# Larger early loads, the value weight split on two engines, and one weight's ternary steps moved within the softmax loop

### What is the reference?

```python
# per core: x is 1024 x 256
qkv = einsum('bsd,fd->bsf', x, W) + b;  q, k, v = split(qkv, 3)
attn = softmax(einsum('bik,bjk->bij', q, k) / 256, axis=1)   # over the queries i
x = layernorm(x + einsum('bij,bjk->bik', attn, v))
ternary(w) = clip(round(w / max(mean|w|, 1e-8)), -1, 1)
h = gelu(x @ ternary(W1).T + b1)                             # W1: 1024 x 256
x = layernorm(x + h @ ternary(W2).T + b2)                    # W2: 256 x 1024
```

### What does the change do?

The two chunks of m's weights become one load with 4112 bytes a partition; the first half of x (transposed) and the value weight become one of 6144, and the second half of x one of 4096. The value weight's high part moves from ScalarE to VectorE, its low part from VectorE to GpSimd in two pieces. Value tiles 0 and 1 are made in turns (both high parts, then the bias products, then the low parts). W1's sign moves from ahead of the softmax loop to its tile 0, where W2's stood; W2's moves to tile 5; W1's sum, total, thresholds and first three ternary quarters move to tiles 1 and 3 to 5. Two more warm-up products are made.

```diff
@@ loads, on the sync engine
-            for f in range(DC):
-                sp.dma_start(wqk[:, f, :], w_qk[f, :, :]).then_inc(wqk_loaded[f], 16)
-            load_piece(0)
-            sp.dma_start(wv_raw[:], w_v).then_inc(wv_loaded, 16)
-            load_piece(1)
-            load_piece(2)
+            sp.dma_start(wqk[:].rearrange("p c n -> p (c n)"), w_qk).then_inc(wqk_loaded, 16)
+            sp.dma_start(xwv_raw, x_wv).then_inc(xwv_loaded, 16)
+            sp.dma_start(p_f[:, 0, :], x_t).then_inc(xt_loaded, 16)
@@ TensorE
+                pe.wait_ge(wqk_loaded, 16)
                 for f in range(DC):
-                    pe.wait_ge(wqk_loaded[f], 16)
...
                 keep_busy(UNTIL_VALUES)
+
+            def bias_terms():
+
                 for c in range(DC):
                     last = products(ps_bias[:, c, :], [(wq[:, f, c * P:(c + 1) * P], bq_bk[:, f, :])
...
-                elif j == TPH:
-
-                    pe.wait_ge(scale_set, W1 + 1)
...
+                    if j == TILES - 2:
+                        pe.wait_ge(scale_set, W1 + 1)
...
+            def values_low_w(j):
+
                 if j == 0:
-                    pe.wait_ge(wv_lo_set, 1)
                     pe.wait_ge(wb_lo_set, 1)
...
+                for k in range(DC):
+                    if j == 0:
+                        pe.wait_ge(wv_lo_set, k + 1)
+                    last = nc.tensor.matmul(ps_v[j], xt_hi[:, k, tile_of(j)], wv_lo[:, k, :], start=False,
+                                            stop=k == DC - 1)
+                last.then_inc(v_psum, 1)
...
             setup()
-            values(0); values(1)
+            values_high(0); values_high(1)
+            bias_terms()
+            values_low_x(0); values_low_x(1)
+            values_low_w(0); values_low_w(1)
             g_unit(0); g_unit(1)
             values(2); values(3)
             scores(0)
-            totals(W1); scores(1)
+            scores(1)
             values(4); g_unit(2); scores(2)
             g_unit(3); values(5); scores(3)
-            scores(4)
+            totals(W1); scores(4)
@@ ScalarE
                 xt_high(0)
-                act.wait_ge(wv_loaded, 16)
-                nc.scalar.activation(wv_hi[:, :, 0:D], wv_raw[:], ACT.Copy).then_inc(wv_hi_set, 1)
...
             sums(W1, range(PARTS))
-            sign(W1)
             for j in range(TILES):
...
                 p_high(j)
                 if j == 0:
+                    sign(W1)
+                elif j == PARTS + 1:
                     sign(W2)
                 elif j <= PARTS:
                     sums(W2, [j - 1])
@@ VectorE
+                dve.wait_ge(xwv_loaded, 16)
+                nc.vector.tensor_copy(wv_hi[:, :, 0:D], wv_raw).then_inc(wv_hi_set, 1)
                 xt_low(0)
-                dve.wait_ge(bv_psum, 1)
-                nc.vector.tensor_copy(v_bias[:, 0:D], ps_bv).then_inc(bv_set, 1)
-                dve.wait_ge(wv_hi_set, 1)
-                nc.vector.tensor_tensor(wv_lo[:, :, 0:D], wv_raw[:], wv_hi[:, :, 0:D].bitcast(F32),
-                                        ALU.subtract).then_inc(wv_lo_set, 1)
...
                 xt_low(1)
+                dve.wait_ge(bv_psum, 1)
+                nc.vector.tensor_copy(v_bias[:, 0:D], ps_bv).then_inc(bv_set, 1)
...
-            abs_sums(W1)
             for j in range(TILES):
...
-                if j == 0:
-                    thresholds(W1)
-                    ternary(W1, 0)
+                if j == 1:
+                    abs_sums(W1)
...
                 if j == 1:
                     take_values(4)
-                    ternary(W1, 1)
                     g_low(2)
                 if j == 2:
                     g_low(3)
                     take_values(5)
-                    ternary(W1, 2)
+                if j == 3:
+                    thresholds(W1)
+                if j in (3, 4, 5):
+                    ternary(W1, j - 3)
@@ GpSimd
             pool.wait_ge(const_set, CONSTS)
+            pool.wait_ge(wv_hi_set, 1)
+            for k in range(DC):
+                nc.gpsimd.tensor_tensor(wv_lo[:, k, 0:D], wv_raw[:, k, :], wv_hi[:, k, 0:D].bitcast(F32),
+                                        ALU.subtract).then_inc(wv_lo_set, 1)
             for j in range(TILES):
                 v_low(j)
...
-WARM_UP = 6
+WARM_UP = 8
```

More of the change, by code:

```diff
@@ L19, with postln_block_kernel @@
 W1, W2 = 0, 1
-def postln_block_kernel(nc, x, x_t, w_qk, w_v, v_row, cols, w1_t, w2_t, out):
+def postln_block_kernel(nc, x, x_wv, x_t, w_qk, v_row, cols, w1_t, w2_t, out):
     S, D = x.shape
@@ L87, in xt_raw @@
             a, b = PIECES[n]
-            return p_f[:].rearrange("p h n -> p (h n)")[:, DC * a:DC * b].rearrange("p (c n) -> p c n", c=DC)
+            block = xwv_raw[:, 0:DC * HALF] if b <= HALF else p_f[:, 0, :]
+            return block.rearrange("p (c n) -> p c n", c=DC)[:, :, a % HALF:a % HALF + b - a]
         h_f = p_f[:].rearrange("p a (c n) -> p (a c) n", n=HALF)
@@ L98, in postln_block_kernel @@
             wqk = sb_early("wqk", [P, DC, 2 * D + 2])
-            wv_raw = sb_early("wv_raw", [P, DC, D])
             tern_raw = sb_early("tern_raw", [P, 2, D * FF // P])
             v_f = sb_early("v_f", [P, TILES, DV])
+        xwv_raw = abs_w[:, W2, 0:DC * (HALF + D)]
+        wv_raw = xwv_raw[:, DC * HALF:].rearrange("p (c d) -> p c d", c=DC)
         wq, bq_bk, wk = wqk[:, :, 0:D], wqk[:, :, D:D + 2], wqk[:, :, D + 2:]
@@ L139, in postln_block_kernel @@
         ps_h = [psum[:, UP[u % len(UP)], :] for u in range(U)]
-        wqk_loaded = [sem(f"wqk_loaded{f}") for f in range(DC)]
-        wv_loaded, bv_loaded, cols_loaded = sem("wv_loaded"), sem("bv_loaded"), sem("cols_loaded")
+        wqk_loaded, xwv_loaded, bv_loaded, cols_loaded = sem("wqk_loaded"), sem("xwv_loaded"), sem("bv_loaded"), sem("cols_loaded")
+        xt_loaded = sem("xt_loaded")
         bv_psum, bv_set = sem("bv_psum"), sem("bv_set")
-        xt_loaded = [sem(f"xt_loaded{n}") for n in range(len(PIECES))]
         tern_loaded = [sem("w1_loaded"), sem("w2_loaded")]
@@ L247, in setup, with tile_of, values_high @@
                 products(ps_dot, [(ones[:], dot_sum[:])]).then_inc(dot_psum, 1)
-            def values(j):
-                rows_j = slice(j * P, (j + 1) * P)
+            def tile_of(j):
+                return slice(j * P, (j + 1) * P)
+            def values_high(j):
                 pe.wait_ge(xt_hi_set, pieces_for((j + 1) * P))
@@ L260, in values, with values_low_x @@
                     pe.wait_ge(dot_set, 1)
-                elif j == TPH:
-                    pe.wait_ge(scale_set, W1 + 1)
                 elif j > TPH:
                     pe.wait_ge(g_lo_set, min(DC + j - TPH, NH * DC))
+                    if j == TILES - 2:
+                        pe.wait_ge(scale_set, W1 + 1)
                     if j == TILES - 1:
                         pe.wait_ge(v_taken, j - 1)
-                products(ps_v[j], [(xt_hi[:, k, rows_j], wv_hi[:, k, :]) for k in range(DC)], stop=False)
+                products(ps_v[j], [(xt_hi[:, k, tile_of(j)], wv_hi[:, k, :]) for k in range(DC)], stop=False)
+            def values_low_x(j):
                 pe.wait_ge(xt_lo_set, pieces_for((j + 1) * P))
-                products(ps_v[j], [(xt_lo[:, k, rows_j], wv_hi[:, k, :]) for k in range(DC)], start=False, stop=False)
+                products(ps_v[j], [(xt_lo[:, k, tile_of(j)], wv_hi[:, k, :]) for k in range(DC)], start=False, stop=False)
+            def values_low_w(j):
                 if j == 0:
-                    pe.wait_ge(wv_lo_set, 1)
                     pe.wait_ge(wb_lo_set, 1)
-                products(ps_v[j], [(xt_hi[:, k, rows_j], wv_lo[:, k, :]) for k in range(DC)],
-                         start=False).then_inc(v_psum, 1)
+                for k in range(DC):
[4 more added lines that the diff above has]
+                last.then_inc(v_psum, 1)
+            def values(j):
+                values_high(j)
+                values_low_x(j)
+                values_low_w(j)
             def g_unit(u):
@@ L317, in totals @@
                 pe.wait_ge(abs_summed, n + 1)
-                pe.wait_ge(v_taken, [1, 7][n])
+                if n == W1:
+                    pe.wait_ge(g_lo_set, NH * DC)
+                else:
+                    pe.wait_ge(v_taken, TILES - 1)
                 products(ps_sums, [(ones[:], part_sum[:, n, :])]).then_inc(abs_psum, 1)
@@ L439, in xt_high @@
                 a, b = PIECES[n]
-                act.wait_ge(xt_loaded[n], 16)
+                if PIECES[n][1] <= HALF:
+                    act.wait_ge(xwv_loaded, 16)
+                else:
+                    act.wait_ge(xt_loaded, 16)
                 nc.scalar.activation(xt_hi[:, :, a:b], xt_raw(n), ACT.Copy).then_inc(xt_hi_set, 1)
@@ L585, in setup @@
                 nc.vector.memset(v_bias[:, D + 1:DV], 0.0).then_inc(const_set, 1)
-                for f in range(DC):
-                    dve.wait_ge(wqk_loaded[f], 16)
+                dve.wait_ge(wqk_loaded, 16)
```

(13 more changed lines are left out.)

### Where does the old version spend its time?

How to read it: one execution, slowest core, us unless ns; L and a number is a source line. 1 busy time by engine, 2 the same in 40 slices (tenths; PEclk the granted TensorE clock), 3 DMA queues, 4 the chain that set the end, 5 groups by cost and what they waited for, 6 DMA issues and landing times.

```text
span 105.2 us, 1608 instructions; the slowest of 8 cores (104.1 to 105.2 us)
## 1 busy us (share of the span) xinstructions
PE 96.9 (92%) x546; PEld 83.8 (80%) x546; DVE 79.9 (76%) x168; ACT 59.9 (57%) x101; POOL 37.2 (35%) x80
## 2 busy tenths in 40 slices
PE   5998999999999999999599999999999999999900
PEld 5877878888888888888388898888888988999900
DVE  0127972887999999997999688796999767876650
ACT  4026579599993997959602442409898448822000
POOL 0000000014522432553806922993291280523440
PEclk9999999999999999999999999999999999999997
DMA  2789999700000000000000000000000000102022
GB/s 50 210 250 318 335 304 213 297 0 0 0 3 0 0 0 3 6 0 0 0 0 0 3 0 6 0 0 0 0 0 0 0 6 31 69 3 100 0 102 97
DMA packets 2314, 6.33 MB, mean 60 GB/s; under 512 B 257, under 2 KB 642, under 8 KB 2050
## 3 DMA queue, kind: packets, MB, share of 16 engines
q1 hardware_dynamic: 2304, 6.23, 19.3%
q10 hardware_dynamic: 2, 0.00, 0.0%
HBM read 5.18 MB, written 1.05 MB: 59 GB/s over the span
## 4 chain that ended last, share of the span: by engine, by line
PE 57%; DVE 20%; ACT 10%; POOL 4%; issue 3%; DMA 3%; POOLq 1%; ACTq 0%; DVEq 0%
PE psum L215 37%; PE psum L349 8%; DVE s_max L651 7%; ACT p_f L478 5%; PE psum L348 4%; DVE p_lo L668 4%; DMA wqk<-in_w_qk 3%; DVE s_bias L659 3%; PE psum L234 2%; DVE g_lo L626 2%; ACT p_hi L483 2%; POOL v_hl L817 2%; PE psum L371 2%; POOL v_scaled L813 1%; ACT g_hi L471 1%
## 5 line engine op out<-in xcount | busy, mean ns | idle before, releaser
L349 PE MATMUL psum<-v_hl,p_hi 128*128 128x512 f32 x56 | 20.2, 397 | 0.0
L348 PE MATMUL psum<-v_hl,p_lo 128*128 128x256 f32 x56 | 15.9, 283 | 1.5 <-POOL v_hl L817 1.5
L493 ACT ACTIVATE x<-x,shift,rstd 128x256 f32<-128x256 f32 x10 | 6.0, 600 | 18.3 <-POOL shift L831 18.3
L813 POOL TENSOR_TENSOR v_scaled<-v_f,p_rsum 128x256 f32<-128x256 f32 x8 | 6.9, 860 | 26.9 <-DVE p_rsum L664 26.5
L215 PE MATMUL psum<-xt_hi,g_lo 128*128 128x512 f32 x32 | 12.7, 398 | 0.2 <-DVE g_lo L626 0.2
L215 PE MATMUL psum<-xt_hi,g_hi 128*128 128x512 f32 x32 | 12.5, 391 | 0.0
L215 PE MATMUL psum<-xt_lo,g_hi 128*128 128x512 f32 x32 | 12.5, 391 | 0.0
L348 PEld LDWEIGHTS psum<-v_hl,p_lo 128*128 128x128 f32 x56 | 10.6, 189 | 2.2 <-issue 1.8
L349 PEld LDWEIGHTS psum<-v_hl,p_hi 128*128 128x128 f32 x56 | 10.5, 188 | 2.1
L478 ACT ACTIVATE p_f<-psum,s_bias 128x1024 f32<-128x1024 f32 x8 | 8.9, 1114 | 5.3 <-DVE s_bias L659 5.2
L824 POOL TENSOR_TENSOR var_eps<-mean_var,eps 128x1 f32<-128x1 f32 x16 | 3.8, 239 | 21.5 <-DVE mean_var L695 21.5
(11 more groups left out here) (97 smaller groups left out, 230.5 us busy)
## 6 DMA issues: line engine op xcount, KB each, us to landing
tern_raw<-in_w_t SPq DMA_DIRECT2D x2, 1024.0 KB, 11.9
x<-in_x SPq DMA_DIRECT2D x2, 512.0 KB, 15.0
out<-x SPq DMA_DIRECT2D x3, 256.0 KB, 2.5
wqk<-in_w_qk SPq DMA_DIRECT2D x2, 257.0 KB, 3.3
p_f<-in_x_t SPq DMA_DIRECT2D x2, 256.0 KB, 6.0
p_f<-in_x_t SPq DMA_DIRECT2D x1, 512.0 KB, 8.2
wv_raw<-in_w_v SPq DMA_DIRECT2D x1, 256.0 KB, 6.5
out<-x SPq DMA_DIRECT2D x2, 128.0 KB, 2.0
```

What stands on the lines that cost most here:

```text
L348: nc.tensor.matmul(*low, start=False, stop=False)
L349: last = nc.tensor.matmul(*high, start=False, stop=j == TILES - 1)
L813: nc.gpsimd.tensor_tensor(v_scaled[:], v_f[:, j, 0:D], p_rsum[:, j:j + 1].broadcast_to([P, D]), ALU.mult).then_inc(v_scaled_set, 1)
```

### How long did it take before?

| quantity | value |
|---|---|
| time, median of 3 | 107.25 us |
| profiled execution: time / span of its slowest core | 107.03 us / 105.2 us |
| span of the 8 cores | 104.1 to 105.2 us |
| busy: PE / DVE / ACT / POOL | 96.9 / 79.9 / 59.9 / 37.2 us |
| chain that ended last: PE / DVE / ACT / POOL | 57% / 20% / 10% / 4% |
| loads: m's weights, 2 of 257 KB, to landing | 3.3 us |
| loads: x pieces, 2 of 256 KB / 1 of 512 KB | 6.0 / 8.2 us |
| load: value weight, 256 KB | 6.5 us |

### Faster or slower?

The kernel now needs 3.9% more time.

The changed kernel takes 111.98 us (median of six; the shortest execution 111.11 us) against 107.23 us. The ratio is 1.0387, with a 95% interval of 1.0328 to 1.0446: slower by about 4.2 us, which makes some 111.4 us. The profiled execution took 111.41 us; its slowest core, core 0, has a span of 109.6 us, the others 106.8 to 109.0 us (before: 104.1 to 105.2 us).

The account below looks back on a forecast made before the run. The prediction took the VectorE-filled softmax loop, from about 19 to 48 us, to decide the kernel's end. It summed 107.25 - 0.3 (front) + 1.5 (loop) = 108.45, say 108.4 us, range 107.0 to 109.4.

Parts of the forecast that it names:

- I give the front 0 to 0.5 us: Loads and start before the softmax loop: first value product starts earlier than 9.36 us, gaining 0 to 0.5, say 0.3 us.
- the wait for both chunks of the weights: Front, TensorE: the weight product at 4.06 us now waits for both chunks together; no separate size given.
- The bias products that it saw move out of the hole: Front, TensorE: bias products move from the idle hole before the first value product to behind the first high parts; unpriced.
- The part on GpSimd: Front: the second part of the value weight's split, now on GpSimd, can be late as well; no separate size.
- The loop: Softmax loop on VectorE: ternary parts in tiles 3 to 5 add about 2.5 us, 1.0 us removed, 1.5 us lost.
- taking them out gained little: Early loop tiles, VectorE: removing the first two ternary parts, ahead of waits of 0.37 and 0.72 us, gains nothing.
- the moved sign: Softmax loop, ScalarE: a 1.90 us sign formerly before the loop enters it and hides behind the delayed VectorE.
- The strongest way to the other side: Front and loop: first scores 1.5 us or more earlier, VectorE finds room in tiles 3 to 5; 106.6 us; faster 0.22.

### Why was the prediction right in direction and wrong in size?

The prediction was 108.4 us, with a range of 107.0 to 109.4 us; the kernel takes 111.98 us (some 111.4 us by the ratio of 1.0387).

**The main cause: the front is late.** In the profiles the row maximum of the first softmax tile, with which the loop begins, comes at 21.92 us on the slowest core after the change and at 18.75 us before. That is 3.17 of the 4.4 us by which the slowest core's span grew. It has two parts.

- *The larger loads are waited for as a whole.* Before, the first matmuls on the weights began with the first half's landing, at 3.78 to 4.21 us. With one load of 514 KB they began at 4.29 to 6.17 us; that one load put into the kernel before made the same spread, 4.22 to 6.54 us. The joined load of x and the value weight is late as well: ScalarE's first work on x came at 6.16 to 7.28 us before and at 7.73 to 9.38 us after. With the weights again in two loads, and the warm-up again of six products, TensorE idled up to 2.89 us for it and the kernel took 114.68 us.
- *TensorE runs at half speed around its idle time.* On three cores, with 0.6 to 1.3 us of idle time ahead of it, the weight product took 3.69 to 3.81 us (2.01 us on three others; before, 2.14 to 3.55 us). On the three that took 2.01 us TensorE then idled 0.7 to 1.0 us for x, and the granted clock fell to 0.50, 1.2 in place of 2.4 GHz, by the first key products; before, no core had such a stretch. The two cores that had neither began their loop at 18.90 and 19.00 us, the six others at 20.46 to 21.92 us. With five more warm-up products, which keep TensorE busy until about 6 us, the weight product took 1.91 to 2.01 us on all cores, no core had the half clock, and the latest first row maximum came at 20.51 us. So about 1.4 us of the late front is this speed, by the traces; by the times it is not settled (109.84 to 110.96 us, ratio 1.0304, with an interval of 1.0099 to 1.0509). Nor is it which idle time the half speed goes with: the slowest core idled 1.02 us ahead of its weight product and took 2.01 us for it. The Trainium skill says, in TensorE: Matmul & The Clock Gate, Part 1, under "What's actually happening", that the engine's default state is throttled and that activity releases it; the 3.69 and 2.01 us for the same eight matmuls fit that.

**The step that failed: "I give the front 0 to 0.5 us" of gain.** It took the 0.51 us that TensorE had idled ahead of its first value product as the most that could change there, and held that the change lets that product start earlier than 9.36 us; on the slowest core it started at 10.06 us, since x landed later. It named the wait for both chunks of the weights and gave it no price, and it counted idle time of TensorE only once. The sign of this term was wrong: 3.17 us lost in place of 0.3 us gained; with this and the measured 1.25 us for the loop, its sum would be 111.7 us. The bias products that it saw move out of the hole mattered too: with the loads and the warm-up of before and all else changed, two cores idled 1.24 and 1.45 us in that hole and ran at half clock behind it, though the other six began their loop at 18.68 to 19.29 us. The part on GpSimd, named as a danger, was none on the slowest core: it ended at 11.74 us, and the products that need it began at 12.25 us behind other work.

**The loop: right, and sized well.** Predicted were 1.5 us lost, since the ternary parts stood in VectorE's waits before and stand on its path now. Measured is 34.21 us from the first row maximum to the last value split, against 32.95 to 32.99 us on seven of the eight cores before: 1.25 us. Of the 1.52 us of the two ternary parts that had stood ahead of waits, 1.20 us came back as longer waits (1.17 and 1.12 us, where they were 0.37 and 0.72 us), so taking them out gained little, as predicted. The same move alone in the kernel before made 34.5 us; VectorE's part without the signs of ScalarE made 34.43 to 35.42 us. So the ternary work is enough for it, and the moved sign adds nothing that shows, as predicted.

**What the loop costs beside that was not foreseen.** The move alone made the kernel 3.0 us slower (110.22 us), twice the longer loop. TensorE waits not only for the last value split, as before (1.20 to 1.47 us), but for the last two (0.38 and 1.40 us); on two of the eight cores its clock falls to one half behind that, and what follows the last split takes 54.9 in place of 53.4 us there. With products of ones in that wait, no core of the profile had the half clock behind it, and two of three executions took 108.94 and 109.0 us. That the idle time brings the fall is supported by this and not proven: the other six cores, and all eight of the changed kernel's profile, had the same waits and kept the full clock.

**How the 4.2 us divide is read from the traces, and stays open by the times.** In the profile of the changed kernel all tails are 53.2 to 53.7 us, so there the move costs only its 1.25 us and the front the rest. By the times, the move alone gives a ratio of 1.029 and the rest of the change without it 1.015, with an interval of 0.994 to 1.036, so with the 1.0387 of the whole they may add up or not; all of the change except the larger loads and the longer warm-up gives 1.0235 (1.0099 to 1.0371). A core pays for the half clock in the front, or behind the loop, or not at all, and the slowest of eight is timed.

**The strongest way to the other side did not come.** The larger loads were to bring the first scores 1.5 us forward; no core's first row maximum came before 18.90 us, where all came by 18.91 us before.

Ruled out: the loads of W1, W2 and what follows them, issued 1.4 us sooner than before, as the reason for the late weights. Held back until the first weights had landed, they left the spread at 4.24 to 6.36 us and the ratio at 1.0355.

### What carries over to other kernels?

Before joining small first loads into a large one, ask what may start on the first part of them: the whole is available only when its last piece lands, and the latest of eight cores counts. Idle time of TensorE may have to be counted twice, as the wait and as the half-speed stretch that can follow it; light products in a hole can earn their place. Work that fills the waits of a busy engine is nearly free there and was not free where the engine had no waits, so look for the row with the idle time behind each operation before moving it.

### What did the runs show of the hardware?

One load of 514 KB lands at very different times on two neighbouring cores. The first use of the weights, VectorE's, comes in the changed kernel at 5.84 and 4.43 us on cores 0 and 1, at 4.72 and 6.15 us on 2 and 3, at 4.70 and 5.38 us on 4 and 5, and at 4.27 and 5.83 us on 6 and 7: in each pair one early and one late. (In the kernel before with one such load cores 6 and 7 were both late, 6.00 and 5.94 us.) With two loads of 257 KB it came at 4.44 to 4.95 us on all eight cores in the profile of the kernel before, and at 4.34 to 5.80 us in that of the changed kernel with the loads of before. So two loads don't always land much sooner as a whole; but TensorE began on the first of them by 4.34 us on every core there. The Trainium skill, HBM Reference, Specifications (TRN2), says that the two cores of a pair share the bandwidth of their memory, which would fit one core of each pair being late. Why a given core is late was not tried further.

The granted clock of the windows can read 1.00 while the durations say that TensorE runs at about half speed. On core 3 of the changed kernel it is 1.00 in every window from 0 to 18 us, yet the eight matmuls of the weight product take 3.69 us there and 2.01 us on core 0. With the weights in two loads in the changed kernel, core 2's first key products take 1.05 us a pair at a granted clock of 1.00, as long as core 1's at 0.50, and fall to 0.62 us a pair by 20 us. In these rows, before any fall of the column, the durations of like matmuls tell the speed, and the column does not. The Trainium skill, TensorE: Matmul & The Clock Gate, Part 1, under "Seeing it yourself", calls the clock's trace events unreliable at times, which these rows bear out.
